# Loads of the routed tiles' rows issued by GpSimd, stores left on SyncE

**Trace summary.** The page is one execution under the profiler, slowest core; times in us unless marked ns, Lnnn a source line. Parts: engine busy times, 40 slices in busy tenths (PEclk is TensorE's granted clock), DMA queues, the critical chain, the costliest instruction groups (busy, mean ns, idle before and its releaser), DMA issues. The chain is left out here.

```text
span 6109.0 us, 140696 instructions
## 1 busy us (share of the span) xinstructions
PE 4172.4 (68%) x48253; PEld 1995.2 (33%) x48968; DVE 5444.7 (89%) x7558; ACT 4782.4 (78%) x6725; POOL 4726.4 (77%) x3398
## 2 busy tenths in 40 slices
PE   7656666666666666666666666666666666789775
PEld 3422222222222222222222222222222222456453
DVE  8889999999999999999999999999999999654333
ACT  5469998998899889998989998998899898354110
POOL 4568888888888888888888888888888888353404
PEclk9889999999999999999999999999999999898998
DMA  4167777777777777777777877777777777011223
GB/s 126 56 133 141 141 143 141 142 141 141 144 144 139 140 141 143 142 142 144 140 139 141 158 141 140 143 145 138 139 142 145 137 142 153 27 62 36 83 74 105
DMA packets 2271184, 780.93 MB, mean 128 GB/s; under 512 B 2179153, under 2 KB 2245044, under 8 KB 2264759
## 3 DMA queue, kind: packets, MB, share of 16 engines
q1 hardware_dynamic: 2229303, 604.19, 48.2%
q0 software_dynamic: 41600, 174.12, 15.1%
HBM read 186.58 MB, written 54.53 MB: 39 GB/s over the span
## 5 line engine op out<-in xcount | busy, mean ns | idle before, releaser
L916 DVE TENSOR_SCALAR_CACHE_REDUCE scores<-ring,step 128x2048 f32<-128x2048 f32 (+2 forms) x2560 | 4779.1, 1919 | 59.2 <-PE ring L843 47.5
L975 ACT ACTIVATE n_op<-scores,bias 128x2048 uint8<-128x2048 f32 x2048 | 4076.0, 1997 | 279.0 <-DVE m_rest L923 278.8
L791 POOL CAST nT<-pairs 128x2048 f16<-128x2048 uint8 x2048 | 3795.0, 1893 | 520.5 <-DMA pairs<-n_op 505.5
L843 PE MATMUL ring<-x_all,q_op 128*128 128x512 bf16 x7746 | 2146.7, 385 | 709.4 <-DVE scores L916 637.2
L843 PEld LDWEIGHTS ring<-x_all,q_op 128*128 128x128 bf16 x8192 | 682.8, 98 | 1861.6 <-DVE scores L916 1187.3
L840 PE MATMUL ring<-x_all,q_op 128*128 128x512 bf16 x1793 | 570.7, 389 | 772.5 <-DVE scores L916 742.5
L855 PE MATMUL pO<-nT,v_op 128*32 128x128 f16 x32768 | 656.9, 223 | 153.4 <-ACT att_g L993 107.8
L855 PEld LDWEIGHTS pO<-nT,v_op 128*32 128x32 f16 x32768 | 479.8, 97 | 600.1 <-issue 516.2
L840 PEld LDWEIGHTS ring<-x_all,q_op 128*128 128x128 bf16 x2048 | 116.6, 97 | 995.5 <-DVE scores L916 978.6
L975 ACT ACTIVATION_READ_ACCUMULATOR n_op<-scores,bias 128x1 f32 x2048 | 395.4, 193 | 0.0
L1768 POOL DMA_INDIRECT z_all<-expert_slots_out,slot_of x64 | 61.6, 963 | 296.4 <-DMA expert_slots_out<-ys 264.3
(11 more groups left out here) (232 smaller groups left out, 3513.9 us busy)
## 6 DMA issues: line engine op xcount, KB each, us to landing
x_all<-keys_transposed POOLq DMA_DIRECT2D x128, 768.0 KB, 8.6
v_st<-value_integers POOLq DMA_DIRECT2D x128, 256.0 KB, 3.4
pairs<-n_op SPq DMA_TRANSPOSE x2048, 2.7
keys_transposed<-kT_s POOLq DMA_DIRECT2D x32, 384.0 KB, 3.3
expert_slots_in<-zero_row SPq DMA_DIRECT2D x9, 1024.0 KB, 11.4
xs<-expert_slots_in SPq DMA_DIRECT2D x36, 256.0 KB, 2.8
expert_slots_out<-ys SPq DMA_DIRECT2D x36, 256.0 KB, 2.2
cT<-in_ctx_T SPq DMA_DIRECT2D x32, 256.0 KB, 2.7
```

The source lines that it names most:

```text
L791: nc.gpsimd.tensor_copy(nT[par][:, j * EK:(j + 1) * EK, :].rearrange("p (a c) b -> p a c b", c=2), src).then_inc(s_un, 1)
L843: mm = nc.tensor.matmul(slot(t, j)[:, n * BANK:(n + 1) * BANK], q_op[b][:, t * P:(t + 1) * P], k_op[b][:, at + n * BANK:at + (n + 1) * BAN ...
L916: nc.vector.tensor_scalar(score[t % 2][:, at:at + width * BANK], slot(t, j)[:, 0:width * BANK], step[b][:, t:t + 1], None, ALU.mult, ALU.m ...
L975: nc.scalar.activation(n_op[par][:, j * EW:(j + 1) * EW], score[par][:, j * EW:(j + 1) * EW], ACT.Exp, bias=bias[par][:], scale=-1.0, accu ...
```

**Timings so far.**

| | us |
|---|---|
| median of 3 runs | 6119.79 (6103.58 to 6123.29) |
| profiled execution | 6110.51 |
| its span | 6109.0 |
| TensorE matmul busy | 4172.4 (68%) |
| VectorE busy | 5444.7 (89%) |
| ScalarE busy | 4782.4 (78%) |
| GpSimd busy | 4726.4 (77%) |

**Reference program.**

```python
scores = sigmoid(xf @ gate_w.T)                     # 8 experts
topk_w, topk_idx = top_k(scores, 2)
topk_w = topk_w / (topk_w.sum(-1) + 1e-20) * 2.5
shared_out = silu(xf @ shared_wg.T) * (xf @ shared_wu.T) @ shared_wd.T
h = silu(einsum('td,efd->etf', xf, exp_wg)) * einsum('td,efd->etf', xf, exp_wu)
all_out = einsum('etf,edf->etd', h, exp_wd)
picked = all_out[topk_idx, arange(T)[:, None]]
return shared_out + (topk_w[..., None] * picked).sum(axis=1)
```

**Patch.** GpSimd issues the 36 loads, between its scatters and its gathers. The waits of a load stay the same: all scatters landed, and the buffer's earlier pair transposed. SyncE keeps the stores.

```diff
@@ sync
-                def load(j):
-                    if j >= XR:
-                        sp.wait_ge(s_zt, QT + PAIR * (j - XR + 1))
-                    sp.dma_start(xs[j % XR][:], x_d[j * PAIR * P:(j + 1) * PAIR * P, :].rearrange("(n p) d -> p n d", p=P)
-                                 ).then_inc(s_xs[j % XR], 16)
-
                 def store(j):
                     sp.wait_ge(s_yc, PAIR * (j + 1))
                     sp.dma_start(y_d[j * PAIR * P:(j + 1) * PAIR * P, :].rearrange("(n p) d -> p n d", p=P), ys[j % XR][:]
                                  ).then_inc(s_ys[j % XR], 16)
-                sp.wait_ge(s_to, 16 * PICKS * QT)
-                for j in range(XR):
-                    load(j)
                 for j in range(NP):
-                    if j + XR < NP:
-                        load(j + XR)
                     store(j)
@@ gpsimd, behind the scatters
+                def load(j):
+                    if j >= XR:
+                        pool.wait_ge(s_zt, QT + PAIR * (j - XR + 1))
+                    pool.dma_start(xs[j % XR][:], x_d[j * PAIR * P:(j + 1) * PAIR * P, :].rearrange("(n p) d -> p n d", p=P)
+                                 ).then_inc(s_xs[j % XR], 16)
+                pool.wait_ge(s_to, 16 * PICKS * QT)
+                for j in range(NP):
+                    load(j)
                 for i in range(XR):
                     pool.wait_ge(s_ys[i], 16 * (NP // XR))
```

**Predicted.** TensorE, with one stall per pair of tiles, was taken to bound the routed-tile loop. Sums of 42 us by waits and 46 us by periods led to 45 us off 6119.79, so 6075 us, range 6058 to 6090 us.

**Outcome.** Change in run time: -1.4%.

| | before | after |
|---|---|---|
| median of 4 runs each, us | 6116.86 (6103.58 to 6123.29) | 6031.56 (6014.08 to 6040.77) |
| ratio, 95% interval | | 0.986 (0.9832 to 0.9888) |
| span of the profiled execution | 6109.0 | 6012.6 |

What follows compares the result with a forecast made beforehand.

Steps and rivals of the forecast that it cites:

- the slower landing from GpSimd: Routed-tile loop: a GpSimd load lands in 3.4 us, hidden in a lead of 8.6 us even at twice that.
- 46 us by periods: Routed-tile loop: pair period 7.12 less two tiles of 2.88 us saves 1.36 us for each of 34 pairs.
- 42 us by waits: Routed-tile loop: TensorE's waits for row loads, 53.6 us, less the start's 11.5 us, would be saved.
- the duration of a tile without a stall: Routed-tile loop: a tile without a stall takes about 2.88 us of TensorE, read from 5883.43 to 5886.32.
- The stretches behind the loop: Behind the routed-tile loop: the gathers and last shared blocks just move forward.
- The feared slow loads of GpSimd: Loop: loads take over 10 us from free buffer to landing, period about 8, kernel about 6150 us; slower 0.03.

**Why the prediction was wrong in size and right in mechanism.**

**The cause of the gain.** The main cause is that a load no longer waits behind a store in SyncE's program. That store waited for the output of a pair whose results came late, while the load's buffer had been free for 7.5 us. In the trace of the kernel before SyncE waits 224.2 us in the loop for copied outputs, ahead of its stores, and 3.1 us for a free buffer, ahead of its loads. With the load given its own stream the loop, from first load to first gather, went from 262.9 to 188.7 us (260.6 and 188.5 in second traces). That it is the moment of issue, and neither GpSimd nor the second queue, was shown both ways. With everything left on SyncE and each load merely put one store earlier, it took 188.2 us. With the loads on GpSimd but held back to their old moment, it took 290.7 us, and with loads and stores both on GpSimd in the old order 321.3 us. This part the prediction had right, and also that the slower landing from GpSimd (3.5 against 2.8 us) would be hidden: a load is now issued 6.8 us before its rows are needed, where 8.6 were expected (three tiles of 2.49 us, less the 0.7 us from the start of the transposes that free its buffer), and with loads held back to one tile before their old moment, about one tile less lead than the change gives, it still took only 197.4 us.

The Trainium skill, "DMA: Bandwidth & Descriptors", section "Anatomy of one DMA — SWDGE (gpsimd) path", says that a DMA's semaphore wait is served by the sequencer that issues it, before dispatch. The traces agree: SyncE issued the load 0.41 us after a store, 7.5 us after the transposes that freed the buffer had ended. Its section "Issuing engines are not separate DMA queues" adds that issuing from several engines saves only the time of issuing; the reordered kernel on SyncE alone, at 188.2 us, agrees that bandwidth was not what the second engine brought.

**The step that failed.** The prediction took 45 us off, from two sums: 46 us by periods and 42 us by waits. The gain in the loop alone was 74 us in the first pair of traces, enough to leave the range (6119.79 less 74 is 6046). The step that failed is the duration of a tile without a stall. The prediction took 2.88 us, from the start of one tile's transposes to the weight load of the next tile's (5883.43 to 5886.32), and so a loss of 7.12 - 2 x 2.88 = 1.36 us for a pair. But that tile was the one behind the stall. It holds the stall's own aftermath: 0.30 us of issue ahead of its first weight matmuls, and transposes and matmuls of 0.44 and 1.45 us where the next tile has 0.39 and 1.35. The same stretch of the timeline had the right figure, which was not read. These lines are of the kernel before, behind the stalled transposes of 5883.43:

```profile
5884.16 1.45 PE L1828 MATMUL pGt<-wgu_e,xsT 128*128 x4 [0.30 <-issue]
5885.45 0.38 PE L1836 MATMUL pUp<-ident,r_hid 128*88 128x128 f32 x2
5885.67 1.03 PE L1844 MATMUL pDn<-wd_e,r_hidT 88*128 x4
5886.53 0.39 PE L1821 MATMUL pTz<-ident,xs 128*128 128x128 f32 x2
5886.75 1.35 PE L1828 MATMUL pGt<-wgu_e,xsT 128*128 x4
5887.94 0.38 PE L1836 MATMUL pUp<-ident,r_hid 128*88 128x128 f32 x2
5888.16 1.03 PE L1844 MATMUL pDn<-wd_e,r_hidT 88*128 x4
```

From the hidden rows' transposes of the stalled tile to those of the next (5885.45 to 5887.94), with no stall between, there are 2.49 us, and 2.49 us is what every tile takes after the change. The loss of this pair was 7.12 - 2 x 2.49 = 2.14 us, not 1.36. It recurs 33 times, not 34 (the first three loads stand ahead of every store), which makes 71 us. The pair that was read is a little under the mean: from one stall to the next there are 7.26 us on average, and 33 x (7.26 - 4.98) makes 75 us, against 74 measured.

**The second sum agreed for the wrong reason.** The prediction's second sum went by TensorE's waits. The waits for rows, 53.6 us less the start, gave 42 us, near the 46. But a wait counts only idle time ahead of one instruction. The waits for rows fell by 41.6 us, exactly as counted; another 9.9 us of waits for issue, behind the stalls, went with them, and the busy time of the matmuls fell from 206.9 to 184.7 us, 22.2 us, for the same work. Together that is 73.7 us. About 16 of the 22 us are lost overlap. Without a stall a tile's first transposes start before the last matmuls of the tile ahead have ended by the profile (5886.53 against 5886.70), and its up and gate matmuls before the transposes have ended; behind a stall they do not. In the pair above TensorE is busy for 0.44 and 5.03 us (from 5884.16 to 5889.19), in all 5.47 where a pair takes 4.98 after the change: 0.49 us in each of 33 pairs. About 6 us are the clock. In the kernel before, the view by windows of 8 us has places like the first of these lines, between lines at full speed:

```profile
5780.00:5788.00 8.00, 5.83 (x19) 3.76 (x18) 2.07 (x6) 1.06 (x3) 0.00 (x0) 0.79 0.15 45
5788.00:5796.00 8.00, 6.93 (x32) 4.72 (x31) 2.46 (x8) 1.70 (x5) 0.00 (x0) 1.00 0.30 94
```

By the starts of the up and gate matmuls in the chain, the pair there took 8.2 us instead of about 7.0, and three others 8.35 to 8.63. From 5735 to 5904, after the change, the granted clock is 1.00 throughout. Neither the overlap nor the clock was a term of the prediction's sum.

**The rest.** The stretches behind the loop only moved forward, as forecast: 102.3 us from first gather to end in both kernels. The first pair of traces differs by another 22 us ahead of the loop, and the medians of the first series by about 11 us more than the loop explains. The cross-attention's end lay anywhere from 5157.5 to 5202.0 us over fourteen traces, with overlap between kernels whose loads are held back and kernels whose loads are not, and a second series gave a ratio of 0.988, or 73 us. So that difference is taken to be spread; its own cause was not looked for, and in the traces of the two kernels alone the changed one is the earlier both times. The feared slow loads of GpSimd did not come: an issue takes 0.72 us, and a load has landed 3.5 us behind it, not over 10.

**What to carry to other kernels.**

Look for an instruction stream in which a transfer that is ready stands behind one that waits for late results: either reorder it or give it another engine, and the reorder alone is enough. When sizing a stall that recurs, take the steady rate from two like points that both lie away from the stall, and not from the stalled step itself or from the sum of waits, which leaves out restart and lost overlap. If idle time grows, expect the price to grow faster than the idle time, because TensorE's clock may fall with it: here a delay of the loads by one more tile added 82 us of idle time and cost 130 us (290.7 to 420.3).

**What was not expected of the hardware.**

The clock of TensorE turned stalls into a loss of more than their length. With 33 idle times of 1.3 us on average, in the kernel before, the granted clock from first load to first gather was 0.96; at 1.7 us, with the loads on GpSimd held back to their old moment, 0.91; at 2.2 us, with loads and stores on GpSimd in the old order, 0.88; at 4.2 us, with the loads one tile later still, 0.79. There the four up and gate matmuls behind a stall took 2.71 us instead of 1.45, which are the two levels of the clock, 1.2 and 2.4 GHz. Filling those 4.2 us down to 1.1 us with 28 useless transposes brought 0.98 and saved 61.5 us; 12 of them, leaving 2.8 us, changed nothing (420.6 against 420.3 us). The length of an idle time alone does not order the runs: four useless transposes in the kernel before left 0.9 us on average and still 0.96, where the 28 left 1.1 us and 0.98. The relation stays open there.

The Trainium skill, "TensorE: Matmul & The Clock Gate", section "HAM oscillation — how this bites in real kernels", describes short bursts of matmuls between waits for DMA, of which each starts at the low clock. The kernel whose loads come one tile too late shows nearly this. With few exceptions every second of its bursts starts at the low clock, its first two transposes taking 0.69 us; in the others these still take 0.44 us, at the high clock, and the fall comes before the up and gate matmuls, which take 2.71 us in both. In the bursts around 5900 us, by the hidden rows' transposes of a burst's second tile the clock is high again (0.38 us).
